# Four graph layers on eight cores: a new timetable for the steps of all engines, and waits named in another order

### What is the reference?

```python
x = _layernorm(x + _L0_gnn_ref(x, adj, ...))   # 8 heads: tanh(adj * Xc Xp^T) Xp, then relu
x = _layernorm(x + _L1_gnn_ref(x, adj, ...))   # hypergraph conv, relu, layer norm, hypergraph conv, + x
x = _layernorm(x + _L2_gnn_ref(x, adj, ...))   # transition = adj * exp(leaky_relu(si + sj)), normalised; 3 hops
x = _layernorm(x + _L3_gnn_ref(x, adj, ...))   # gate by degree, sigmoid Q K, scores * adj, normalised, Wl and Wr
```

### What was edited?

Two things change. In some 60 helper and step functions on GpSimd, ScalarE and VectorE the waits ahead of an instruction change places: as a rule the wait for this pair's fresh input (count `n`) now stands first and the wait for an older pair's reader (count `p`) behind it. And `PLAN` and `BANK` are new throughout, made with other durations for the steps; the filler falls from 115 matmuls to 101. No instruction that computes is added, removed or altered. The lists hold one number for each pair.

```diff
 PLAN = {
-    "xt_loaded": [72, 600, 2568, 3156, 3809, 4351, 4954, 5529],
+    "adj_loaded": [72, 168, 324, 468, 1051, 1734, 3143, 3186],
+    "xt_loaded": [120, 660, 2922, 3695, 4205, 4922, 5456, 5967],
-    "once_w_0": [120],
-    "adj_loaded": [216, 264, 696, 744, 2744, 2800, 3014, 3070],
+    "once_w_0": [216],
-    "once_w_2": [312],
+    "once_w_2": [372],
-    "once_w_1": [456],
+    "once_w_1": [756],
...
-    "prop": [927, 1213, 3345, 4127, 4726, 5494, 6127, 6921],
+    "prop": [522, 844, 1344, 2635, 3423, 4362, 5230, 6352],
-    "xp": [781, 2575, 3159, 3846, 4444, 4961, 6294, 8224],
+    "xp": [1165, 2929, 3759, 4435, 4929, 5568, 6511, 8133],
-    "once_gamma_h": [1964],
+    "once_gamma_h": [3100],
-    "once_w1_hi": [2407],
+    "once_w1_hi": [3672],
-    "x_next_0": [3409, 5072, 7829, 9616, 12315, 14984, 17461, 20187],
+    "x_next_0": [3389, 5325, 7779, 9507, 12318, 15280, 17414, 20457],
...
-    "layer_stats_3": [12507, 13227, 19411, 21934, 23331, 24215, 26177, 26696],
+    "layer_stats_3": [12577, 13204, 19539, 22067, 23243, 24703, 26034, 26849],
-    "rstd_3": [12662, 13424, 19655, 22094, 23530, 24334, 26311, 26815],
+    "rstd_3": [12807, 13319, 19646, 22231, 23493, 24810, 26164, 26955],
-    "x_next_3": [12793, 13532, 19769, 22340, 23637, 24450, 26411, 26915],
+    "x_next_3": [12982, 13490, 19796, 22422, 23652, 25018, 26315, 27105],
-    "stored": [12903, 13642, 19880, 22450, 23747, 24560, 26521, 27025],
+    "stored": [13093, 13600, 19906, 22533, 23762, 25129, 26425, 27216],
...
 BANK = {
-    "att_0": [3, 1, 0, 2, 3, 1, 3, 3],
+    "att_0": [3, 2, 0, 6, 2, 5, 7, 7],
-    "conv": [0, 1, 2, 6, 7, 5, 4, 5],
+    "conv": [1, 5, 5, 7, 0, 6, 0, 6],
...
             def rstd_of(k, n, p):
+                wait(pool, f"mv{k}", n)
                 wait(pool, f"x{k + 1}", p)
-                wait(pool, f"mv{k}", n)
                 pool.tensor_tensor(var_eps[k][:, :], mean_var[k][:, :, 1],
                                    (eps_quarter if k == 1 else eps)[:, :], ALU.add)
...
             def zT_hi_0_step(n, p):
+                wait(act, "zT_0", n)
                 wait(act, "y1_0", p)
                 wait(act, "zT_lo_0", p)
-                wait(act, "zT_0", n)
                 hi(zT_hi[:, 0, :, :].rearrange("p k n -> p (k n)"), ps("zT_0", p), "zT_hi_0")
...
             def res1_step(n, p):
+                wait(dve, "conv", n)
                 wait(dve, "x2", p)
                 wait(dve, "x1_rest", n)
-                wait(dve, "conv", n)
                 for g in range(G):
...
```

More of the change, by code:

```diff
@@ new lines @@
+    "once_w_2": [372],
+    "edge_0": [413, 732, 1222, 2394, 3272, 3681, 4908, 5521],
+    "xT0_hi": [416, 2711, 3487, 3997, 4603, 5248, 5759, 6825],
+    "once_v_2": [420],
+    "edge_1": [439, 761, 1261, 2505, 3340, 3903, 5087, 5564],
+    "inc_b": [458, 780, 1281, 2524, 3359, 3922, 5106, 5583],
+    "xT0_lo": [487, 2781, 3558, 4068, 4785, 5319, 5830, 6896],
+    "x0_loaded": [516, 2866, 4965, 7463, 9155, 12014, 14822, 16772],
+    "prop": [522, 844, 1344, 2635, 3423, 4362, 5230, 6352],
+    "once_v_3": [564],
@@ new lines @@
+    "once_w_3": [612],
+    "prop_read": [637, 936, 1437, 2774, 3590, 4519, 5423, 7047],
+    "once_v_1": [708],
+    "deg_inv_0": [716, 978, 1479, 3048, 3745, 4592, 5538, 7089],
+    "deg_inv_1": [734, 996, 1497, 3262, 3763, 4666, 5556, 7107],
+    "node_r": [753, 1015, 1516, 3347, 3782, 4764, 5622, 7259],
+    "once_w_1": [756],
+    "once_wp_hi": [1008],
+    "once_wp_lo": [1081],
+    "xp": [1165, 2929, 3759, 4435, 4929, 5568, 6511, 8133],
+    "once_c_lo": [1206],
+    "xp_read": [1333, 3091, 4705, 6908, 9223, 11650, 14509, 16838],
@@ new lines @@
+    "xpT_turned": [1417, 3286, 4784, 7021, 9315, 11730, 14960, 17030],
+    "xpT_hi": [1480, 3540, 4940, 7084, 9853, 11793, 15042, 17104],
+    "xpT_lo": [1543, 3603, 5027, 7147, 9936, 11884, 15124, 17167],
+    "xpT_read": [1615, 3848, 5099, 7218, 10008, 11984, 15431, 17238],
+    "xcT": [1634, 3688, 5159, 7251, 10066, 13128, 15460, 17298],
+    "once_wk0_hi": [1691],
+    "once_bk_01": [1691],
+    "once_u": [1706],
+    "once_wk12_hi": [1744],
+    "once_u_col": [1809],
+    "xcT_read": [1840, 3798, 5452, 7341, 10250, 13219, 15550, 17541],
[9 rows of a table added]
@@ new lines @@
+    "once_e_sum": [2380],
+    "tanh_1": [2391, 4370, 6630, 8275, 11343, 14208, 16014, 19254],
+    "gate_arg": [2427, 2710, 9996, 11770, 15540, 17952, 20532, 22483],
+    "once_wlr_hi": [2487],
+    "headsT": [2512, 4577, 6750, 8694, 11475, 14328, 16155, 19380],
+    "gate": [2583, 9902, 11695, 15378, 17814, 20398, 22346, 24645],
+    "once_wlr_lo": [2596],
+    "headsT_read": [2661, 4698, 6899, 8815, 11596, 14449, 16276, 19529],
+    "heads": [2732, 4828, 7322, 8940, 11667, 14688, 16348, 19920],
@@ new lines @@
+    "once_hbqk": [2764],
+    "res0": [2795, 4891, 7393, 9085, 11944, 14751, 16701, 20015],
+    "once_wqk_hi": [2803],
+    "once_wqk_lo": [2870],
[3 rows of a table added]
+    "once_gamma_h": [3100],
+    "once_beta_turned": [3113],
+    "once_beta_w2": [3306],
+    "x_next_0": [3389, 5325, 7779, 9507, 12318, 15280, 17414, 20457],
+    "once_w2_lo": [3402],
+    "pxT": [3513, 5449, 7903, 9631, 12622, 15531, 17655, 20581],
+    "pxT_hi": [3622, 5586, 8045, 9803, 12732, 15640, 17764, 20690],
+    "once_w1_hi": [3672],
@@ new lines @@
+    "pxT_lo": [3685, 5649, 8144, 9877, 12795, 15703, 17886, 20766],
[8 rows of a table added]
+    "hid_stats": [4468, 6099, 8828, 11270, 14196, 16290, 18632, 21451],
+    "hid_mv": [4619, 6248, 9144, 11486, 14436, 16468, 18762, 21581],
[12 rows of a table added]
+    "conv": [6425, 7366, 11189, 13410, 16068, 18093, 20493, 22825],
[14 rows of a table added]
+    "si_hi": [7979, 9787, 13192, 15323, 17770, 19719, 22395, 23954],
+    "y12_1": [7993, 9359, 13497, 14732, 18624, 19964, 22260, 24130],
+    "y0_bias": [8024, 9629, 13194, 15289, 17736, 19781, 22673, 23959],
+    "si_col": [8032, 9806, 13294, 15467, 17946, 19819, 22433, 24058],
@@ new lines @@
+    "si_diag": [8160, 9829, 13475, 15490, 17969, 20088, 22499, 24095],
[3 rows of a table added]
+    "e_both": [8371, 10085, 13749, 15805, 18223, 20290, 22844, 24340],
+    "e_exp": [8492, 10207, 13939, 16068, 18374, 20412, 23014, 24468],
+    "alpha": [8537, 10252, 14038, 16113, 18598, 20499, 23059, 24513],
[12 rows of a table added]
+    "xgT": [10137, 11580, 16245, 17887, 20449, 22401, 24659, 25643],
+    "xg_hi": [10200, 11646, 16326, 17950, 20837, 22520, 24722, 25706],
+    "xg_lo": [10285, 11710, 16408, 18160, 21059, 22584, 24872, 25769],
[3 rows of a table added]
@@ new lines @@
+    "qkT": [10655, 11935, 16493, 19064, 21517, 22911, 24984, 25854],
+    "qk_tanh": [10823, 12096, 16782, 19455, 21678, 23101, 25145, 26015],
+    "qk": [10915, 12276, 16874, 19547, 21882, 23192, 25237, 26107],
+    "gram": [11100, 12532, 17118, 19646, 22030, 23449, 25407, 26277],
+    "scores": [11237, 12642, 17227, 19922, 22139, 23558, 25515, 26385],
+    "rz_1": [11276, 12121, 16890, 20671, 21659, 23309, 25266, 26136],
+    "s_hi": [11311, 12700, 17718, 19967, 22235, 23750, 25560, 26430],
+    "s_lo": [11360, 12750, 17889, 20202, 22408, 23799, 25610, 26480],
@@ L577, in edge_0_step @@
             def edge_0_step(n, p):
+                wait(pool, "edge_n", n)
                 wait(pool, "edge_1", p)
-                wait(pool, "edge_n", n)
                 pool.tensor_scalar(edge_m[:, :], edge_n[:, :], 1.0, 1.0, ALU.max, ALU.mult).then_inc(sem("edge_0"), 1)
@@ L601, in s_lo_step @@
             def s_lo_step(n, p):
+                wait(pool, "s_hi", n)
                 wait(pool, "mix_1", p)
-                wait(pool, "s_hi", n)
                 pool.tensor_tensor(s_lo[:, :, :], scores[:, :, :], value(s_hi[:, :, :]), ALU.subtract) \
@@ L608, in xT0_lo_step @@
             def xT0_lo_step(n, p):
+                wait(pool, "xT0_hi", n)
                 wait(pool, "xp", p)
-                wait(pool, "xT0_hi", n)
                 pool.tensor_tensor(xT0_lo[:, :, :, :], xt_in[:, :, :, :], value(xT0_hi[:, :, :, :]), ALU.subtract) \
@@ L617, in x1_rest_step @@
                     pool.wait_ge(sem("b2_half"), 1)
+                wait(pool, "x1", n)
                 wait(pool, "res1", p)
-                wait(pool, "x1", n)
                 pool.tensor_tensor(x1_rest[:, :, :], xs[1][:, :, :], rows(b2_half), ALU.add) \
@@ L631, in hid_pow_0_step @@
             def hid_pow_0_step(n, p):
+                wait(pool, "hid_mv", n)
                 wait(pool, "z", p)
-                wait(pool, "hid_mv", n)
                 pool.tensor_tensor(hid_ve[:, :], hid_mv[:, :, 1], eps[:, :], ALU.add)
@@ L652, in si_diag_step @@
             def si_diag_step(n, p):
+                wait(pool, "si_col", n)
                 wait(pool, "si", p)
-                wait(pool, "si_col", n)
                 units = ident[:, :].unsqueeze(1).to_broadcast([P, G, P])
@@ L703, in gate_step @@
             def gate_step(n, p):
+                wait(act, "gate_arg", n)
                 wait(act, "xg", p)
```

(77 more changed lines are left out.)

111 lines of the change are left out of this document (30 added, 81 removed), and 195 rows, old and new, of tables (BANK, PLAN).

### Where does the old version spend its time?

How to read it: one execution, slowest core, us unless ns; L and a number is a source line. 1 busy time by engine, 2 the same in 40 slices (tenths; PEclk the granted TensorE clock), 3 DMA queues, 4 the chain that set the end, 5 groups by cost and what they waited for, 6 DMA issues and landing times.

```text
span 291.1 us, 5786 instructions; the slowest of 8 cores (286.1 to 291.1 us)
## 1 busy us (share of the span) xinstructions
PE 265.3 (91%) x2007; PEld 226.5 (78%) x2007; DVE 219.6 (75%) x600; ACT 171.0 (59%) x344; POOL 118.9 (41%) x248
## 2 busy tenths in 40 slices
PE   7599989999898989999998999999999999999960
PEld 5498878888787778878876988978888898767740
DVE  0366889969759877997889699788969988786362
ACT  2157554655745584658576866855783694544431
POOL 3014162523343260366352425634465464662351
PEclk9789999999999999999999999999999999999995
DMA  6883321310010010010111000100010000000002
GB/s 104 266 304 139 108 75 45 93 46 3 0 39 0 2 36 2 0 38 2 38 36 36 2 0 5 36 3 0 2 36 1 2 10 27 34 5 36 2 0 73
DMA packets 7837, 12.31 MB, mean 42 GB/s; under 512 B 640, under 2 KB 5888, under 8 KB 7552
## 3 DMA queue, kind: packets, MB, share of 16 engines
q1 hardware_dynamic: 7808, 11.94, 13.8%
HBM read 9.84 MB, written 2.10 MB: 41 GB/s over the span
## 4 chain that ended last, share of the span: by engine, by line
PE 47%; DVE 18%; POOL 12%; ACT 9%; issue 9%; DMA 3%; SPq 0%; ACTq 0%; DVEq 0%; POOLq 0%
PE psum L1514 25%; PE psum L1780 4%; POOL rstd L557 4%; DMA adjT<-in_adj_t 3%; DVE stats L1004 3%; ACT x L698 2%; PE psum L1578 2%; PE psum L1524 2%; PE psum L1570 2%; DVE wts L1047 2%; DVE hid_stats L1155 2%; PE psum L1832 2%; PE psum L1698 1%; PE psum L1844 1%; POOL shift L560 1%
## 5 line engine op out<-in xcount | busy, mean ns | idle before, releaser
L1780 PE MATMUL psum<-ones_r 128*128 128x512 f32 x115 | 33.0, 429 | 2.1 <-DVE ones_r L1387 2.1
L1780 PEld LDWEIGHTS psum<-ones_r 128*128 128x128 f32 x115 | 22.6, 206 | 6.7 <-DVE ones_r L1387 2.1
L698 ACT ACTIVATE x<-res,shift,rstd 128x256 f32<-128x256 f32 x32 | 17.5, 596 | 11.8 <-POOL shift L560 11.7
L557 POOL TENSOR_TENSOR rstd<-var_eps,minus_half 128x2 f32<-128x2 f32 x32 | 22.9, 716 | 2.5
L1514 PE MATMUL psum<-wk_hi,xT_hi 128*128 128x258 f32 (+1 forms) x64 | 23.1, 361 | 0.0
L1019 DVE TENSOR_TENSOR att<-psum,adjT 128x512 f32<-128x512 f32 x32 | 20.5, 679 | 2.5 <-PE psum L1578 2.4
L1514 PE MATMUL psum<-wk_hi,xT_lo 128*128 128x258 f32 (+1 forms) x64 | 21.6, 338 | 0.0
L1514 PE MATMUL psum<-wk_lo,xT_hi 128*128 128x258 f32 (+1 forms) x64 | 21.6, 337 | 0.0
L1514 PE MATMUL psum<-w_hi,zT_hi 128*128 128x256 f32 x64 | 18.8, 294 | 1.7 <-DVE zT_lo L999 1.7
L698 ACT ACTIVATE wts<-wts,shift,rstd 128x256 f32<-128x256 f32 x24 | 13.1, 597 | 11.7 <-POOL shift L560 11.7
L620 POOL TENSOR_TENSOR x_rest<-x,b_half 128x512 f32<-128x512 f32 x8 | 11.2, 1395 | 21.4 <-DVE res L1102 20.1
(11 more groups left out here) (205 smaller groups left out, 892.8 us busy)
## 6 DMA issues: line engine op xcount, KB each, us to landing
xt_in<-in_xt SPq DMA_DIRECT2D x8, 256.0 KB, 2.7
x<-in_x SPq DMA_DIRECT2D x8, 256.0 KB, 2.7
out<-wts SPq DMA_DIRECT2D x8, 256.0 KB, 2.2
wts<-in_w SPq DMA_DIRECT2D x1, 1028.0 KB, 14.3
wts<-in_w SPq DMA_DIRECT2D x1, 1027.0 KB, 10.5
adjT<-in_adj_t SPq DMA_DIRECT2D x8, 128.0 KB, 5.7
wts<-in_w SPq DMA_DIRECT2D x1, 769.0 KB, 16.4
vec<-in_v SPq DMA_DIRECT2D x2, 384.0 KB, 13.9
```

Of the source, the lines that this page charges most:

```text
L557: pool.tensor_tensor(rstd[k][:, :], var_eps[k][:, :], minus_half[:, :], ALU.pow) \
L698: last = act.activation(dst[:, g, :], res[k][:, g, :], ACT.Identity, scale=rstd[k][:, g:g + 1], bias=shift[k][:, g:g + 1])
L1780: pe.matmul(ps("warm_up", p), ones_r[:, :], ones_r[:, :].unsqueeze(1).to_broadcast([P, 4, P]), start=True, stop=True)
```

### What were the times without the change?

| | before |
|---|---|
| median of 3 runs | 292.7 us (292.35 to 294.17) |
| profiled execution, its own time | 292.9 us |
| its span, slowest core (core 7) | 291.1 us |
| spans of the 8 cores | 286.1 to 291.1 us |
| mean granted TensorE clock, core 7 | 0.975 of full speed |
| busy VectorE / ScalarE / GpSimd | 219.6 / 171.0 / 118.9 us |
| chain that ended last | PE 47%, DVE 18%, POOL 12%, ACT 9%, issue 9%, DMA 3% |

### Did it help?

The edit saved 4.3% of the run time.

| | before | after |
|---|---|---|
| median of all 4 runs | 293.44 us | 280.45 us |
| undisturbed runs (3 each) | 292.35 to 294.17 us | 280.11 to 280.65 us |
| ratio of the undisturbed runs | | 0.9566, 95% interval 0.9513 to 0.9618: faster |
| profiled execution, its own time | 292.9 us | 280.65 us |
| span, slowest core | 291.1 us (core 7) | 278.8 us (core 4) |

In some executions, of the kernel before and of the changed one alike, two or four cores of one die run at a granted clock of 0.83 to 0.93 throughout; undisturbed runs are those without this, and the ratios are taken from them alone.

The account below looks back on a forecast made before the run. TensorE was taken to bound the kernel. First normalisation at 36, 237.2 us planned from there, 4 to 8 of slip, 3.6 for the end and 1.8 beyond the span gave 283 to 287; predicted 286.0 us, range 279 to 294.

Parts of the forecast that it names:

- What bounds the kernel: Whole span: TensorE is busy 265.3 of 291.1 us, 33.0 of them filler; order can change only some 59 us.
- That the old plan was too hopeful and the new one believable: Tail, variance instruction to normalisation: trace takes 1.50 us, old plan gave 1.00, new gives 1.50; new head also believable.
- What the naming of the waits costs or gives: Some 60 steps in 8 pairs, a quarter on the chain: 0.07 us each could give back 8 us; slower 0.18.
- The head: Up to the first normalisation: planned 33.89 plus some 2 us of lateness gives 36, 4 us earlier than before.
- The slip that was to remain: First to last normalisation: a third to two thirds of the old 12.1 us, 4 to 8 us, added to 237.2 planned.
- The 3.6 us from the last normalisation to the end: After the last normalisation: the store and the end add 3.6 us, as in the kernel before.
- the 1.8 us from the span to the time: Beyond the span: the execution's time was to be 1.8 us more than its span.
- The filler: TensorE's matmuls that feed nothing: 115, taking 33.0 us, fall to 101; no separate gain was given.

### Why the prediction had direction and range right and three of its steps wrong

**The main cause.** From pair 1's first normalisation on the changed kernel does what its timetable says: 217.80 us planned, 217.79 taken, where the old kernel planned 218.43 and took 229.40. Of these 11.6 us the new order and banks give 6.7 (the new timetable with the old waits took 222.7 us there, and 284.78 us in all, a ratio of 0.977 to the old kernel), and the new naming of waits the other 4.9, as an instruction now itself carries the wait for the data that come last (on VectorE 0.04 us from the statistics to the aggregation, where it was 0.11). The reverse run, the old timetable with the new waits, took 288.02 us, a ratio of 0.9873. Both parts are causes; the order is the larger. Of its 6.7 us 1.8 are work that it does earlier, in a head that grew no longer (331 matmuls ahead of pair 1's first normalisation, 315 before). In which other steps the order wins, and whether the new banks have a share of their own, stays open: order and banks were not tried apart, since under the old banks the engines would wait for each other in a ring in the new order.

**What bounds the kernel: right.** The forecast said that TensorE carries the time and that order can only change the some 59 us in which it does no work. TensorE's time without work, span less busy plus filler, fell from 58.8 us to 48.5, which is 10.3 of the 12.3 us that the span lost.

**That the old plan was too hopeful and the new one believable: right.** The forecast read this from the tail, where the new plan allows 1.50 us from the variance instruction to the normalisation and the old allowed 1.00. The changed kernel takes 1.48 there (273.71 to 275.19). The lateness at the end fell from 18.3 to 4.1 us. It is the short handoffs that the new plan fits: with the old waits the stretch behind pair 1's first normalisation took 222.70 us in place of the planned 217.80.

**What the naming of the waits costs or gives: wrong in sign.** The forecast held it as a danger only, an estimated 0.07 us lost at each handoff when a wait stands behind the data's. The size was right and the direction was not: at all 494 places of the kernel before and all 492 of the changed one that have more than one wait, the trace shows the wait that is named first on the instruction itself, so the fresh data's wait, now named first, is the one that it carries. From the end of the aggregation to the variance instruction the gap went from 0.14 to 0.08 us, from the statistics to the aggregation from 0.11 to 0.04. With the waits put back both gaps were the old ones, and the kernel took 1.8% of the old time more. With VectorE's waits alone renamed the stretch behind pair 1's first normalisation was 3.4 us shorter than with none, with those of GpSimd and ScalarE alone 1.4. The step should have begun with a gap of the trace at an instruction that has two waits beside one that has one, or with the waits that the trace shows on an instruction and on the separate ones ahead of it, and not with the order of lines in the source.

**The head: the gain came and was not kept.** The forecast put the first normalisation at 36, 4 us earlier than before, and carried these 4 to the end. It came at 34.53, 5.8 earlier, but pair 1's came at 57.40, only 0.7 earlier. The plan itself accounts for 2.7 us of the 5.1 that were lost between them: it puts 19.36 us between the two where the old put 16.63. The other 2.4 are lateness, which grew there by 3.5 us (0.64 to 4.15) where it had grown by 1.1. With the old waits it grew by 1.4 to 3.0 us over the eight cores, so most of it is there without the new ones. The stretch holds more: 113 instructions of VectorE start ahead of pair 1's first normalisation, before 100, mostly the adjacency steps of one more pair. And of the second layer's weights, whose preparation the forecast took to stand behind the first normalisation at 33.89, three steps are planned ahead of it, at 31.00 to 33.06. The chain that ended last runs through a weight transfer there and then over VectorE; start us, us, what:

```profile
9.50 16.88 DMA wts<-in_w
26.40 0.88 DVE wts L1173 x2
...
38.89 0.69 DVE xpT_lo L997
```

The gate's arguments of pair 0, planned at 24.27, wait for the transfer and come at 26.40; the low part of pair 1, planned at 36.03, comes at 38.89. That the late weights push the rest of VectorE's order is read from the chain and was not tried. On this core alone TensorE's clock may add to it, which was not tried: from 40 to 50 us the granted clock was 0.84, as it stood at 0.50 from 39.8 to 43.2 us; TensorE had waited 1.48 us for this low part, up to 39.63. On the other seven cores it stayed at 1.00 there, and the lateness grew by 2.5 to 2.9 us in place of 3.5. The clock is in the old numbers too. The old plan's 6.2 us of lateness are those of its slowest core, which was granted 0.85 from 0 to 15 us and 0.92 from 15 to 30; over the eight cores it was 1.2 to 6.2. Their mean of the first normalisation moved from 37.6 to 33.8 us and that of pair 1's from 55.5 to 56.1, so on the average core nothing of the head's gain was left there.

**The slip that was to remain: too large.** The forecast let 4 to 8 us of lateness grow between the first and the last normalisation, a third to two thirds of the old 12.1, and leaned to the upper half. 3.5 grew, all before pair 1's first normalisation; after it none did. Here the size of a term was off: the slip was carried over from the old kernel as a third to two thirds, and part of it was the handoffs, which the same change shortened. With the new plan and the old waits 4.9 us of lateness grew after pair 1's first normalisation. The 3.6 us from the last normalisation to the end (275.19 to 278.8) and the 1.8 us from the span to the time (278.8 to 280.65) came as forecast.

**The filler.** The forecast named the fall from 115 to 101 matmuls without a price of its own. Without 16 of them in the middle of the run the old kernel took a ratio of 1.0026: TensorE was idle in their place (busy 26.58 against 28.42 us of 30), and on five cores its granted clock fell to 0.94 there. So fewer filler matmuls in the middle of the run are not why the changed kernel is faster; those of the head and the tail were not tried.

### What carries over to other kernels?

Hold a planned order against the trace, step by step: where the lateness grows steadily, the durations in the plan are too short (here by 11.0 us in 218, of which the handoffs were 2.9 to 3.8), and a plan made anew with durations nearer to the trace can be worth some per cent with no instruction of the work changed (here 2.3% with the waits untouched, new banks included). Where an instruction waits for two things, see in the trace which of the two it carries itself, and let it be the one that comes last; here that was 0.06 to 0.1 us at each such handoff, 1.8% in all, and the one carried was the one named first (at 494 places of 494 before, 492 of 492 after). A gain at the head is worth only what of it is still there at the next pair.

### What did the runs show of the hardware?

- In these traces an instruction started sooner after its data where it carried the data's wait itself than where that wait stood in a wait instruction ahead of it. Over all cores of the profiled executions the median gap from a high part of a layer's input to its low part on VectorE was 131 ns with the data's wait ahead and 33 ns with it on the instruction; from the scores to their high part on ScalarE 116 and 34 ns (both in the new timetable; 94 where the separate instruction held one wait and not two); from the aggregation to GpSimd's variance instruction 145 and 80 ns. Each came with the naming on the consumer's engine, whatever the other engines did.
- These gains added up: from pair 1's first normalisation to the last one VectorE's alone took 3.4 us off 222.7, GpSimd's and ScalarE's alone 1.4, all together 4.8 to 4.9.
- From pair 1's first normalisation on, the eight cores keep step to 0.3 us, in 218 in the changed kernel and in 229 before; the 2 to 5 us between their spans arise ahead of it, where the weights are loaded and where on some cores the granted clock fell (before, on three of the eight, which were the three latest at the first normalisation, 38.8 to 40.3 us against 35.3 to 37.7).
- Where TensorE had no filler in the stretch from 45 to 75 us and was busy for 26.6 us of its 30, the granted clock fell to 0.94 on five cores of eight, and these took about 1 us more from pair 1's first normalisation to pair 4's (76.0 to 76.2 us against 75.1); on the other three, busy for 26.5 us, it stayed at 1.00.
